# One program for the output projection, the routing and the experts, with the first weights loaded early

## What was changed

The two stages become one program with one barrier at its end, and their buffers get fixed places. The loads of the weights of experts 0 and 1 are issued after six blocks of the Wo stage, into the place of `wo_raw`; their splits follow blocks 12, 13 and 14 on ScalarE and VectorE. SyncE now waits for the scatters itself and then reads the table; right behind it, without a wait for the gathered rows, come the loads for experts 2 to 4. On ScalarE, the rows of experts 0 and 1 are taken before the first silu, with no splits of weights between them.

```diff
+def mixture(nc, base, ...):
+        @block.sync
+        def _(sp):
+            route.sync(sp, load_weights)
+            experts.sync(sp)
...
 # stage_route, sync
-            with sp.Fori(0, NB // 2 - 1) as i:
+            with sp.Fori(0, 3) as i:
+                step(i)
+            sp.wait_ge(wo_lo, PARTS)
+            load_weights(sp)
+            with sp.Fori(3, NB // 2 - 1) as i:
                 step(i)
...
+                sp.wait_ge(scattered[k], NB // 2 * (16 * TOPK))
 # stage_route, scalar (after the Exp of a block; vector alike, after choose)
+                    if last:
+                        weights_hi(act, i * 2 + k)
...
 # stage_route, gpsimd
-            for k in range(2):
-                pool.wait_ge(scattered[k], NB // 2 * (16 * TOPK))
 # stage_experts
+        def load_weights(sp):
+            for e in range(2):
+                load_gu(sp, e)
+            for e in range(2):
+                load_dn(sp, e)
+            load_t(sp, 0)
+
+        def sync(sp):
             sp.dma_start(table[:], ...).then_inc(table_in, 16)
-            sp.dma_start(ident[:], ident_d).then_inc(const_in, 16)
-            load_gu(0)
-            for c in range(CH):
-                sp.wait_ge(x_in[0][c], 16)
-            load_gu(1)
-            load_dn(0)
-            load_dn(1)
-            load_t(0)
-            load_gu(2)
-            load_gu(3)
-            load_gu(4)
-            load_dn(2)
-            load_dn(3)
+            load_gu(sp, 2)
+            load_gu(sp, 3)
+            load_dn(sp, 2)
+            load_dn(sp, 3)
+            load_t(sp, 1)
+            load_gu(sp, 4)
...
+        def weights_hi(act, b):        # weights_lo(dve, b): the same with the low parts
+            if b in (NB - 4, NB - 3):
+                gate_up_hi(act, b - (NB - 4))
+            if b == NB - 2:
+                down_hi(act, 0)
+                down_hi(act, 1)
+                rests_hi(act, 0)
...
+            turn_hi(0)
+            turn_hi(1)
             act.wait_ge(h_blank, 2)
-            gate_up_hi(0)
-            turn_hi(0)
-            gate_up_hi(1)
-            down_hi(0)
-            down_hi(1)
-            rests_hi(0)
-            turn_hi(1)
             silu(0)
```

More of the change, by code:

```diff
@@ L14 @@
 from contextlib import ExitStack
+from dataclasses import dataclass
+from typing import Callable
 import numpy as np
@@ L65, in split3, with __init__, __call__ @@
     return ((a[LO], b[HI]), (a[HI], b[LO]), (a[HI], b[HI]))
+@dataclass
+class Programs:
+    sync: Callable
+    tensor: Callable
+    scalar: Callable
+    vector: Callable
+    gpsimd: Callable
+class Place:
+    def __init__(self, nc, prefix, base):
+        self.nc, self.prefix, self.base, self.end = nc, prefix, base, 0
+    def __call__(self, name, shape, dt=F32, kb=None):
+        at = self.end if kb is None else int(kb * 1024)
+        size = 4
+        for n in shape[1:]:
+            size *= n
+        if dt == BF16:
+            size //= 2
+        self.end = at + -(-size // 32) * 32
+        return self.nc.alloc_sbuf_tensor_at(self.prefix + name, shape, dt, offset=self.base + at)
 def stage_project(nc, passed, x, wqk, wv, bv, cos, sin, ident_d, qk_d, v_d):
@@ L796, in _, with stage_route @@
             loop(pool, HKV, step)
-def stage_route(nc, passed, x, wo, bo, rw, ident_d, lower_d, o_d, x1_d, sum_d, slot_d, wo_raw, wo_in):
+def stage_route(nc, base, ident, sems, passed, x, wo, bo, rw, ident_d, lower_d, o_d, x1_d, sum_d, slot_d, wo_raw, wo_in):
     with ExitStack() as ctx:
-        def sb(name, shape, dt=F32):
-            return ctx.enter_context(nc.sbuf_tensor("p3_" + name, shape, dt))
+        sb = Place(nc, "p3_", base)
         def ps(name, shape):
@@ L808, in sem @@
         def sem(name):
-            return ctx.enter_context(nc.semaphore("p3_" + name))
+            return sems.enter_context(nc.semaphore("p3_" + name))
         PARTS = 4
+        ot = [sb(f"ot{k}", [P, H, 2, P], F32R, kb=1 + 16 * k) for k in range(2)]
+        wo_s = [sb(f"wo{s}", [P, H, C], F32R) for s in "hl"]
         wo_last = sb("wo_last", [P, H - WO_EARLY, C])
-        wo_s = [sb(f"wo{s}", [P, H, C], F32R) for s in "hl"]
-        ident, lower, ones = sb("ident", [P, P]), sb("lower", [P, P]), sb("ones", [P, P])
+        lower, ones = sb("lower", [P, P]), sb("ones", [P, P])
         bo_b = sb("bo_b", [P, C])
@@ L820, in stage_route @@
         zero = sb("zero", [P, C])
-        ot = [sb(f"ot{k}", [P, H, 2, P], F32R) for k in range(2)]
         xr = [sb(f"xr{k}", [P, C]) for k in range(2)]
@@ L839, in stage_route @@
         slot_i = [sb(f"slot_i{k}", [P, TOPK], U32) for k in range(2)]
+        assert sb.end <= 138 * 1024
         acc = [ps(f"acc{k}", [P, C]) for k in range(2)]
@@ L860, in stage_route @@
         iota_ready, tok_next = sem("iota_ready"), sem("tok_next")
-        block = ctx.enter_context(nc.Block())
         def wo_part(n):
@@ L873, in load_block, with sync @@
             sp.dma_start(xr[k][:], x[bass.ds(b * P, P), :]).then_inc(xr_in[k], 16)
-        @block.sync
-        def _(sp):
+        def sync(sp, load_weights):
             load_block(sp, 0, 0)
@@ L911, in _, with tensor @@
                 sp.wait_ge(sum_out[k], 16 * (NB // 2))
-        @block.tensor
-        def _(pe):
+                sp.wait_ge(scattered[k], NB // 2 * (16 * TOPK))
+        def tensor(pe):
             PART = H // PARTS
@@ L976, in _, with scalar @@
             sums(NB - 1)
-        @block.scalar
-        def _(act):
+        def scalar(act, weights_hi):
             act.wait_ge(wo_in, 16)
@@ L985, in _, with step @@
                 nc.scalar.copy(wo_s[HI][:, part, :], wo_part(n)).then_inc(wo_hi, 1)
-            def step(i, first):
+            def step(i, first, last=False):
                 for k in range(2):
@@ L997, in step, with vector @@
                     nc.scalar.activation(et[:], top[:], ACT.Exp, bias=ntop[:], accum_out=esum[:]).then_inc(exped, 1)
-            loop(act, NB // 2, step)
-        @block.vector
-        def _(dve):
+                    if last:
+                        weights_hi(act, i * 2 + k)
+            step(0, True)
+            with act.Fori(1, NB // 2 - 2) as i:
+                step(i, False)
+            for i in (NB // 2 - 2, NB // 2 - 1):
+                step(i, False, last=True)
+        def vector(dve, weights_lo):
             nc.vector.memset(zero[:], 0.0).then_inc(zeroed, 1)
@@ L1069, in place, with step @@
                 nc.vector.tensor_tensor(slot_i[k][:], slot[:], over[:], ALU.add).then_inc(placed, 1)
-            def step(i, first, second=False):
+            def step(i, first, second=False, last=False):
                 for k in range(2):
@@ L1079, in step, with gpsimd @@
                     choose(b)
+                    if last:
+                        weights_lo(dve, b)
             step(0, True)
             step(1, False, second=True)
-            with dve.Fori(2, NB // 2) as i:
+            with dve.Fori(2, NB // 2 - 2) as i:
                 step(i, False)
+            for i in (NB // 2 - 2, NB // 2 - 1):
+                step(i, False, last=True)
             place(NB - 1, 1, NB // 2 - 1, False)
-        @block.gpsimd
-        def _(pool):
+        def gpsimd(pool):
             nc.gpsimd.iota(iota_e[:], [[1, E]], base=0, channel_multiplier=0, allow_small_or_imprecise_dtypes=True)
@@ L1130, in _, with stage_experts @@
             step(NB // 2 - 1, False, last=True)
-            for k in range(2):
-                pool.wait_ge(scattered[k], NB // 2 * (16 * TOPK))
-def stage_experts(nc, passed, gu, dn, ident_d, slot_d, x1_d, sum_d, even, even_in):
+    return Programs(sync, tensor, scalar, vector, gpsimd)
+def stage_experts(nc, base, ident, sems, passed, gu, dn, slot_d, x1_d, sum_d, even, even_in):
     GU = 3 * P
@@ L1138, in stage_experts @@
     with ExitStack() as ctx:
-        def sb(name, shape, dt=F32):
-            return ctx.enter_context(nc.sbuf_tensor("p4_" + name, shape, dt))
+        sb = Place(nc, "p4_", base)
         def ps(name, shape):
@@ L1145, in sem @@
         def sem(name):
-            return ctx.enter_context(nc.semaphore("p4_" + name))
+            return sems.enter_context(nc.semaphore("p4_" + name))
         WCOLS = NC * GU + C
-        ident = sb("ident", [P, P])
+        w_raw = [sb(f"w_raw{k}", [P, WCOLS], kb=183 + 8 * k) for k in range(2)]
+        t_raw = sb("t_raw", [P, C])
+        t_x = [sb(f"t_x{k}", [P, C], F32R) for k in range(2)]
+        w_s = [[sb(f"w{k}{s}", [P, WCOLS], F32R, kb=138 + 16 * k + 8 * (s == "l")) for s in "hl"] for k in range(2)]
+        xg = [[sb(f"xg{k}{c}", [P, C]) for c in range(CH)] for k in range(2)]
         table = sb("table", [P, P, 2])
@@ L1153, in stage_experts @@
         gateT = sb("gateT", [P, E, CH])
[L1154 to L1159, removed]
+        assert sb.end <= 183 * 1024
+        xT = [sb(f"xT{s}", [P, NC, CAP], F32R, kb=1 + 4 * (s == "l")) for s in "hl"]
         sg, sgt = sb("sg", [P, CAP]), sb("sgt", [P, CAP])
@@ L1163, in stage_experts @@
```

(165 more changed lines are left out.)

## What the kernel has to compute

```python
x = layernorm(x + attn(x) @ Wo + bo)
logits = x @ router_weight.T
probs = softmax(logits)
topw, topi = top_k(probs, 8);  topw = topw / sum(topw)
pos = rank of this token among those that chose the expert  # dropped from 256 on
xe[flat_e, pos] = x
g, u = split(einsum('ech,ehf->ecf', xe, gate_up_proj))      # 2 x 192 columns
ye = einsum('eci,eih->ech', silu(g) * u, down_proj)
y = sum over the 8 choices of topw * ye
out = layernorm(x + y)
```

## Baseline

| | |
|---|---|
| median of 3 runs | 2230.33 us (2229.84 to 2231.75) |
| span of the profiled execution | 2199.1 us |
| PE busy | 2038.6 us (93%) |
| DVE busy | 1639.0 us (75%) |
| ACT busy | 1363.7 us (62%) |
| POOL busy | 873.5 us (40%) |
| PE wait at the table's transposes (L1284) | 25.0 us, once |
| PE wait for the first rows (L1247) | 4.1 us, once |
| PE wait for the first hidden rows (L1260) | 6.2 us, once |

### One profiled run, no edit

One profiled execution on the slowest core, in us unless ns is written; L12 is line 12 of the kernel. 1 busy time (PEld: TensorE's weight loads), 2 busy tenths in 40 slices (PEclk: granted clock), 3 DMA queues, 4 the chain that ended last, 5 costly groups with the idle time before them and its releaser, 6 DMA issues. The chain is left out here.

```text
span 2199.1 us, 40883 instructions
## 1 busy us (share of the span) xinstructions
PE 2038.6 (93%) x13314; PEld 1813.4 (82%) x13314; DVE 1639.0 (75%) x3105; ACT 1363.7 (62%) x2735; POOL 873.5 (40%) x821
## 2 busy tenths in 40 slices
PE   8999969999999999999999999899938999999990
PEld 6888858988889988889888998688828999999980
DVE  5899967877678776787767876466637888888874
ACT  3677756766567665676666766322217778778771
POOL 1000013333233332333323332077765777777760
PEclk9999979999999999999999999999959999999995
DMA  7555563110431105301062000666628999999987
GB/s 240 191 214 216 215 237 121 68 61 17 148 117 50 58 21 171 109 30 58 21 230 92 25 25 20 264 236 234 226 75 254 298 298 292 296 297 298 296 217 246
DMA packets 142293, 361.90 MB, mean 165 GB/s; under 512 B 17824, under 2 KB 35360, under 8 KB 137504
## 3 DMA queue, kind: packets, MB, share of 16 engines
q1 hardware_dynamic: 109344, 292.34, 37.7%
q0 software_dynamic: 32768, 67.26, 12.7%
HBM read 223.62 MB, written 136.05 MB: 164 GB/s over the span
## 5 line engine op out<-in xcount | busy, mean ns | idle before, releaser
L601 PE MATMUL p_S<-p_kT,p_q 128*128 128x512 f32 (+3 forms) x1920 | 475.5, 378 | 25.9 <-DMA p_q<-qk_scratch 19.4
L601 PEld LDWEIGHTS p_S<-p_kT,p_q 128*128 128x128 f32 x1920 | 325.2, 191 | 75.3 <-issue 21.8
L793 POOL TENSOR_SCALAR p_prob<-p_prob,p_inv 128x128 f32<-128x128 f32 (+7 forms) x256 | 192.6, 752 | 468.6 <-DVE p_inv L741 468.6
L793 POOL TENSOR_SCALAR p_prob<-p_prob,p_inv,p_part 128x1024 f32<-128x1024 f32 x128 | 153.6, 1200 | 494.4 <-DVE p_inv L746 494.4
L613 PE MATMUL p_TP<-p_ident,p_prob 128*128 128x128 f32 x2176 | 304.0, 274 | 1.8 <-DVE p_pT1l L752 1.8
L1488 POOL DMA_INDIRECT sum_scratch<-p_y,p_tokT x128 | 236.0, 1843 | 84.3 <-ACT p_y L1352 64.4
L730 DVE TENSOR_REDUCE p_nmax<-p_S 128x1 f32<-128x1024 f32 (+7 forms) x256 | 251.7, 983 | 22.9 <-PE p_S L601 21.8
L613 PEld LDWEIGHTS p_TP<-p_ident,p_prob 128*128 128x128 f32 x2176 | 245.7, 141 | 26.0 <-DVE p_pT1l L752 5.6
L688 ACT CAST p_pT1h<-p_TP 128x512 fp32r<-128x512 f32 (+3 forms) x320 | 154.8, 526 | 153.0 <-PE p_TP L613 152.8
L688 ACT CAST p_pT0h<-p_TP 128x512 fp32r<-128x512 f32 (+3 forms) x320 | 155.2, 527 | 149.8 <-PE p_TP L613 148.5
L632 PE MATMUL p_O<-p_pT0h,p_v 128*128 128x256 f32 x1088 | 227.6, 293 | 6.0 <-DVE p_pT0l L752 6.0
(11 more groups left out here) (214 smaller groups left out, 4545.0 us busy)
## 6 DMA issues: line engine op xcount, KB each, us to landing
p_w_raw<-in_gu SPq DMA_DIRECT2D x64, 768.0 KB, 6.9
qk_scratch<-p_qout SPq DMA_DIRECT2D x80, 512.0 KB, 2.6
o_scratch<-p_oT SPq DMA_DIRECT2D x128, 256.0 KB, 2.1
p_ot<-o_scratch SPq DMA_DIRECT2D x32, 1024.0 KB, 7.2
p_q<-qk_scratch SPq DMA_DIRECT2D x15, 2048.0 KB, 9.3
p_w_raw<-in_gu SPq DMA_DIRECT2D x64, 256.0 KB, 8.4
v_scratch<-p_vout SPq DMA_DIRECT2D x16, 512.0 KB, 3.2
p_t_raw<-in_dn SPq DMA_DIRECT2D x32, 256.0 KB, 8.4
```

Source lines behind the costliest of these rows:

```text
L601: mm = nc.tensor.matmul(out, x, y, start=(n == 0), stop=(n == 2))
L793: nc.gpsimd.tensor_scalar(prob[k][:, cols], prob[k][:, cols], inv[:, k:k + 1], scale, ALU.mult, ALU.mult).then_inc(normed, 1)
```

## Measured

Run time stayed within half a per cent, down by 0.21%.

The changed kernel takes 2225.30 us (2222.58 to 2228.08, 20 runs), the kernel before 2229.69 us (2226.46 to 2232.11, 20 runs). The ratio is 0.9979 with an interval of [0.9973, 0.9985]: 4.4 us faster by the medians, about 0.2%. The profiled execution took 2223.41 us and spans 2221.5 us.

What follows compares the result with a forecast made beforehand. The prediction took TensorE as busy nearly throughout both stages, with only the border, held by GpSimd, DMA and short waits, able to change. Terms -1 - 3 + 2 + 0.5 = -1.5 us gave 2228.8 us, between 2223 and 2233.5 us.

Steps and rivals of the forecast that it cites:

- the likeliest case: Whole kernel: time within 0.2% of before, chance 0.58; faster by over 0.2% had 0.25, slower 0.17.
- The sum of -1.5 us: Border between the stages and second expert: -1 (barrier) - 3 (second expert) + 2 (first gathers) + 0.5 (last scatters) us.
- The first expert waits for rows and not for weights, so early loading takes nothing off that chain: First expert's gate and up: TensorE's 4.1 us wait ended with a gather, so early loading takes nothing off.
- The barrier between the programs is worth 1 us: Last scatter to table, 3.0 us: the scatter's landing stays, the barrier goes, an estimated 1 us less.
- ScalarE, free of late splits, starts the second expert 2.5 to 3 us earlier: Second expert's transposes: without late weights in between, ScalarE copies them 2.5 to 3 us earlier; counted as -3 us.
- The loads behind the table delay the first rows by 2 us: Behind the table: about 2.3 MB of loads for experts 2 and 3 run beside the first gathers, delaying them 2 us.
- The splits in the last blocks cost 0.5 us, and the Wo blocks stay as they are: After block 14: low parts, near 2.8 us of VectorE, push its last places back while GpSimd scatters; counted +0.5 us.
- Loading 2.3 MB during the Wo blocks fits: Wo blocks: loading 2.3 MB there should fit into the free time of the queues; no term in the sum.

Runs made afterwards that it cites:

- One program with the old loops: Program-only kernel (one program, weights loaded and split at the old place) with ScalarE's, VectorE's and SyncE's Wo-stage loops as before, against the kernel before: 2222.05 us, 0.9985.
- second trace of before: The kernel before, unchanged, run once more for another trace: 2230.4 us, span 2228.6 us.

## Afterwards

### Why the prediction was right on the whole, and which steps were not

The forecast was 2228.8 us in a range of 2223 to 2233.5 us, most likely within 0.2% of before. Measured were 2225.3 us, 0.21% less with an interval of 0.15 to 0.27%: inside the range, on the border of the likeliest case. The sum of -1.5 us came out at about a third of the measured 4.4 us, and that it came so near is in part luck: in the traces the terms that it adds up come to about +0.5 us (a border 1.4 us shorter, last scatters 1.8 us later), so that what made the kernel faster stood outside of the sum.

**The main cause of the gain is the joining of the two programs, and not the early weights.** With one program but the weights loaded and split at their old place, the kernel took 2224.0 us where before took 2230.1 us (0.9975 [0.9964, 0.9986]), the same gain as the full change within the intervals (0.9979 [0.9973, 0.9985]). One program with the old loops too was 0.9985 [0.9976, 0.9994].

Two parts of it show in every trace in which all pairs are scattered. The first is the barrier: from last scatter to the table 3.99 us with two programs, 2.17 to 2.19 us with one. The second is the pace of TensorE's projection in the Wo stage, which the forecast left as it was. It shows in the stage's second and third block, in which nothing is late: they take 12.53 and 12.93 us with two programs, 12.26 and 12.67 us with one, since three products of the projection take 0.70 us with two programs and 0.68 us with one. Over 16 blocks that would be an estimated 4 us, but how much of it reaches the time is not shown, since most later blocks are paced by the late releases described below. What brings it was not tried alone; the buffers' fixed places are in every kernel with one program. The length of the whole stage does not settle it: it is 267.3 us in a second trace of before and 264.6 us in the changed kernel, but 264.3 and 266.2 us in two kernels without splits in the blocks, and on another chip 261.1 us with two programs and 261.5 us with one.

Behind the second expert's gate and up the changed kernel is 2.1 us shorter (539.4 to 537.3 us). Of that 1.1 us lie in the step to the third expert's, and this part goes with the early weights: all kernels that have them take 9.01 to 9.08 us there, those without 9.35 to 10.17 us. In the second trace of before TensorE waited 5.3 us ahead of this step, and its granted clock in the next 10 us was 0.70; in the changed kernel it waited 3.4 us, and the clock was 0.83 (1.00 is the upper level, 2.4 GHz, and 0.50 the lower, 1.2 GHz).

Step by step:

- *The first expert waits for rows and not for weights, so early loading takes nothing off that chain.* Right. With the weights already split, table to first gate and up grew from 11.0 us to 14.1 us, and with the loads behind the table held until the rows were in it was 11.0 us again.
- *The barrier between the programs is worth 1 us.* Right in kind, too small: 1.8 us.
- *ScalarE, free of late splits, starts the second expert 2.5 to 3 us earlier.* Right: from the first expert's gate and up to the second's 10.48 us, 13.13 us in the second trace of before.
- *The loads behind the table delay the first rows by 2 us.* Mis-sized: 3.5 us (7.16 to 10.71 us from the table to the first transposes). With these loads held until the rows were in, the stretch was 7.07 us and the kernel took 2222.4 us. The Trainium skill, "DMA: Bandwidth & Descriptors", "Issuing engines are not separate DMA queues", says that transfers started by different engines run on the same 16 DMA engines and interleave; the trace agrees, with a wait for rows of 7.7 us beside the loads and 4.1 us without them. So the border gains 1.8 + 2.7 us and gives 3.5 us back; with 0.5 us from a shorter turn it is 1.4 us shorter in all (28.1 to 26.7 us from last scatter to the second gate and up).
- *The splits in the last blocks cost 0.5 us, and the Wo blocks stay as they are.* This is the step that failed. From TensorE's last projection to the last scatter it became 34.2 us from 32.4 us, so the delay was there, but the stage as a whole got 2.7 us shorter. The forecast read the stage from one trace, in which blocks came 12.9 us apart. That trace spanned 2199.1 us, while all timed runs took 2226 us or more; the time outside of the span, which had been held to be the reason, is only 1.8 us in the second trace (2230.4 us with a span of 2228.6 us). In that second trace blocks 2 to 14 are mostly 15.3 us apart, since VectorE and ScalarE are released up to 4.7 us after TensorE's matmuls ended. Of the 28.4 us by which its stage is longer, TensorE waits 17.7 us for ScalarE's copies, and an estimated 9 us are its lower clock (0.96 granted from 1400 to 1630 us, 1.00 in the first trace). With half of GpSimd's indirect writes to the slot table (the scatters) left out, all of these late releases are gone and the kernel takes 2192.8 us where before takes 2229.4 us. In the changed kernel two blocks fewer have them (11 against 13): blocks 13 and 14 are on time and come 12.4 and 13.0 us behind the block ahead of them, and the 2.8 us of splits then lengthen the last block (14.9 us against 11.0). With the splits put behind the last block, blocks 13 and 14 are late again and the time is 2228.5 us. But one program without splits in the blocks, with 13 late releases, is as fast as the change, so this pattern can't be the cause of the gain.
- *Loading 2.3 MB during the Wo blocks fits.* Right: TensorE's waits for that stage's activations are 8.5 us, once, at the stage's start, before and after.

### What to carry to other kernels

Before a trace is read, hold its span against the timed runs: 2199 us against 2226 us and more meant that the stage ahead of the change did not run as in the timed runs. Moving loads off a chain gains only where the chain waits for them, and what is then issued in their place can cost as much (3.5 us lost at the rows, 2.7 us won at the second expert); a small wait that keeps bulk loads behind a short gather was worth 2.9 us by the medians. Try the parts of a change alone: here the plain one, one program instead of two, carried the gain. And compare the pace of the work that the change leaves alone: moved buffers came with matmuls that follow each other faster.

### What the runs showed of the hardware that was not expected

TensorE's updates of its semaphores could stay out for up to 4.9 us after its matmuls ended, while it went on with further matmuls, and then two of them were recorded within 0.06 us of each other. Where this happened the release came in nearly all cases about 1.5 us after the issue of the last of GpSimd's 8 small indirect writes had ended; leaving out GpSimd's add moved nothing in that distance, and leaving out half of the writes, so that their run ended 3.7 us or more ahead of TensorE's turn, removed the late releases in all blocks. It is not bound to the program: of two traces of the same kernel one has none in 16 blocks (2199.1 us), the other has 13 (2228.6 us). An overlap of TensorE's turn with a run of scatters is not enough for it: 14 turns have it in the first of these traces, and none is late. It is not needed either: in the second trace one release is 1.1 us late though the run's last issue had ended 0.5 us before the turn did. What holds the updates stays open.

At the same shapes, order and clock, TensorE's projection matmuls followed each other faster in every kernel with one program than in any with two. In the same block three products take 0.70 us in the second trace of before and 0.68 us in the changed kernel; the reason was not tested, and the buffers' places differ:

```profile
1418.49 0.39 PE L924 MATMUL p_acc<-p_wol,p_ot 128*128 128x512 f32 x1
...
1419.19 0.39 PE L924 MATMUL p_acc<-p_wol,p_ot 128*128 128x512 f32 x1
```

```profile
1418.59 0.39 PE L954 MATMUL p_acc<-p_wol,p_ot 128*128 128x512 f32 x1
...
1419.27 0.39 PE L954 MATMUL p_acc<-p_wol,p_ot 128*128 128x512 f32 x1
```

A scatter's issue on GpSimd, 0.98 us as a rule, took 2.56 us beside one of VectorE's early splits:

```profile
1611.38 1.76 DVE L1422 TENSOR_TENSOR p_w1l<-p_w_raw,p_w1h 128x1536 fp32r<-128x1536 f32 x1
1611.43 2.56 POOL L1147 DMA_INDIRECT slot_scratch<-p_pair,p_slot_i  x1 [0.30 <-issue]
```
